# Row scalings of the norms moved from VectorE to ScalarE, their small constants to GpSimd

### Which function is being tuned?

```
# L0: rmsnorm of the attention output, ahead of the MLP
attn_out = attn_out @ out_w + out_b + residual
out = x * rsqrt(mean(x * x) + 1e-6) * postnorm_w
out = gelu(out @ mlp_w1 + mlp_b1) @ mlp_w2 + mlp_b2 + residual
# L1: layer norm ahead of the token mixing, and again ahead of the channel mixing
xa = (x - mean) * rsqrt(var + 1e-5) * ln1_w + ln1_b
sx = concat(state_row, xa[:, :-1]) - xa
...
y = (y - gm) * rsqrt(gv + 1e-5) * gn_w + gn_b      # one norm for each head
x = x + y * g @ Wo.T
xc = (x - mean) * rsqrt(var + 1e-5) * ln2_w + ln2_b
```

### Which lines change?

The multiplications by a row's scale go from VectorE's `tensor_scalar` to ScalarE's `activation` (Identity with a scale and a bias for each partition). The layer norm's form changes from (x - mean) * rstd to x * rstd + offset, with offset = -mean * rstd. GpSimd adds the epsilons and makes the offsets. The squares of the rms norm carry the factor 1/C in their scale. ScalarE's loop is unrolled by two. On TensorE, the transposes to `xc` come ahead of `decay1`.

```diff
 # TensorE
                     proj("r", 3, wr, g1)
-                    decay1(g1)
+                if c: turn_xc(g2)
+                if b: decay1(g1)
                 if a: scores_T(1, g0)
-                if c: turn_xc(g2)
 # ScalarE
+            def rms_norm(g):
+                act.wait_ge(rms_done, g + 1)
+                for t in range(TT):
+                    last = fn(nrm[:, t, :], res[:, t, :], ACT.Identity, scale=rms[:, t:t + 1])
+                last.then_inc(nrm_done, 1)
+
+            def ln_norm(i, x, dst, g):
+                act.wait_ge(offset_done[i], g + 1)
+                for t in range(TT):
+                    last = fn(dst[:, t, :], x[:, t, :], ACT.Identity, scale=rstd[:, i, t:t + 1],
+                              bias=offset[:, i, t:t + 1])
+                last.then_inc(xh_done[i], 1)
+
+            def affine(use, x, w, bias, g):
+                full(act, use, g)
+                for h in range(H):
+                    last = fn(x[:, h, :, 1:L + 1], seqs(psum(use)[:, h * T:(h + 1) * T]), ACT.Identity,
+                              scale=cols[:, w, h:h + 1], bias=cols[:, bias, h:h + 1])
+                freed(last, use)
+
+            def group_affine(g):
+                taken(act, "rstd", g)
+                for h in range(H):
+                    last = fn(z[:, h, :], z[:, h, :], ACT.Identity, scale=gn_half[:, 0, h:h + 1],
+                              bias=gn_half[:, 1, h:h + 1])
+                last.then_inc(z2_done, 1)
...
                 if a: q_out(g0); k_out(0, g0); k_out(1, g0)
+                if b: affine("xa", xa, LN1W, LN1B, g1)
+                if c: group_affine(g2)
...
                 if b: keep("k", k1[:, :, :, :], g1)
+                if c: ln_norm(1, x2, xh2, g2)
                 if a: exps(0, g0); exps(1, g0)
-                if b:
-                    keep("r", r1[:, :, :, :], g1)
-                    decay_tanh(g1)
+                if b: keep("r", r1[:, :, :, :], g1)
+                if c: affine("xc", xc, LN2W, LN2B, g2)
+                if b: decay_tanh(g1)
...
                 if b: gate_tanh(g1)
-                if a: norm_T(g0)
+                if a: rms_norm(g0); norm_T(g0)
...
-                if a: exp_table()
+                if a: exp_table(); ln_norm(0, x1[:, par, :, :], xh, g0)
 # GpSimd
             def rms_power(g):
+                pool.wait_ge(ss_done, g + 1)
+                tt(ssm[:, :], ss[:, :], eps[:, 0, :], add).then_inc(ssm_done, 1)
...
             def ln_power(i, g):
-                pool.wait_ge(vare_done[i], g + 1)
+                pool.wait_ge(mv_done[i], g + 1)
+                tt(vare[:, i, :], mv[:, i, :, 1], eps[:, 1, :], add).then_inc(vare_done[i], 1)
+                tt(less_mean[:, i, :], mv[:, i, :, 0], minus_one[:, :], mult).then_inc(vare_done[i], 1)
+                pool.wait_ge(vare_done[i], g * 2 + 2)
                 tt(rstd[:, i, :], vare[:, i, :], power[:, :], ALU.pow).then_inc(rstd_done[i], 1)
+                pool.wait_ge(rstd_done[i], g + 1)
+                tt(offset[:, i, :], less_mean[:, i, :], rstd[:, i, :], mult).then_inc(offset_done[i], 1)
 # VectorE: rms_mean, rms_norm, ln_norm, the additions of epsilon, the affine parts of
 # shifted and gated are gone; the order of what is left stays
```

More of the change, by code:

```diff
@@ L41 @@
 MIX_ORDER = (2, 1, 3, 0, 4)
-SETUP = 10
+SETUP = 13
 L1_CONST = 2
@@ L92, in build @@
         power = sb("power", [P, TT])
+        minus_one = sb("minus_one", [P, TT])
+        eps = sb("eps", [P, 2, TT])
         ones = sb("ones", [P, P], bf16)
@@ L136, in build @@
         vare, rstd = sb("vare", [P, 2, TT]), sb("rstd_ln", [P, 2, TT])
+        less_mean, offset = sb("less_mean", [P, 2, TT]), sb("offset", [P, 2, TT])
         xh, xh2 = sb("xh", [P, TT, C]), sb("xh2", [P, TT, C])
@@ L223, in build @@
         ss_done, ssm_done, rms_done, nrm_done = sem("ss_done"), sem("ssm_done"), sem("rms_done"), sem("nrm_done")
-        stat_done, mv_done, vare_done, rstd_done, xh_done, edge_done, sx_done = (
-            [sem(f"{n}{i + 1}_done") for i in range(2)] for n in ("stat", "mv", "vare", "rstd", "xh", "edge", "sx"))
+        stat_done, mv_done, vare_done, rstd_done, offset_done, xh_done, edge_done, sx_done = (
+            [sem(f"{n}{i + 1}_done") for i in range(2)]
+            for n in ("stat", "mv", "vare", "rstd", "offset", "xh", "edge", "sx"))
         xx_done = sem("xx_done")
@@ L739, in squares @@
                 for t in range(TT):
-                    last = fn(nrm[:, t, :], res[:, t, :], ACT.Square, accum_out=ss[:, t:t + 1])
+                    last = fn(nrm[:, t, :], res[:, t, :], ACT.Square, scale=C ** -0.5, accum_out=ss[:, t:t + 1])
                 last.then_inc(ss_done, 1)
+            def rms_norm(g):
[21 more added lines that the diff above has]
+                last.then_inc(z2_done, 1)
             def norm_T(g):
@@ L832, in exp_table, with both @@
                 fn(table[:, :], power[0:1, 0:1], ACT.Exp)
-            def both(g0, g1, g2):
+            def both(g0, g1, g2, par):
                 a, b, c = (g is not None for g in (g0, g1, g2))
                 if a: q_out(g0); k_out(0, g0); k_out(1, g0)
+                if b: affine("xa", xa, LN1W, LN1B, g1)
+                if c: group_affine(g2)
                 if b:
@@ L874, in _ @@
             act.wait_ge(setup, SETUP)
[L875 to L882, removed]
+            both(0, None, None, 0)
+            both(1, 0, None, 1)
+            with act.Fori(2, GROUPS - 2, 2) as i:
+                both(i, i - 1, i - 2, 0)
+                both(i + 1, i, i - 1, 1)
+            both(GROUPS - 2, GROUPS - 3, GROUPS - 4, 0)
+            both(GROUPS - 1, GROUPS - 2, GROUPS - 3, 1)
+            both(None, GROUPS - 1, GROUPS - 2, 0)
+            both(None, None, GROUPS - 1, 1)
         @blk.gpsimd
@@ L1032, in residual @@
                 freed(tt(dst, psum(use)[:, :].rearrange("p (t c) -> p t c", t=TT), x, add), use)
[L1034 to L1043, removed]
             def norm_low(g):
@@ L1076, in ln_var, with shifted @@
                 last.then_inc(mv_done[i], 1)
[L1077 to L1088, removed]
+            def shifted(i, use, x, d, g):
                 nc.vector.tensor_copy(x[:, :, :, 0].rearrange("p h b -> p (h b)"),
@@ L1091, in shifted @@
                                       ).then_inc(edge_done[i], 1)
[L1092 to L1095, removed]
                 dve.wait_ge(edge_done[i], g + 1)
@@ L1188, in gated @@
             def gated(g):
[L1189 to L1192, removed]
                 dve.wait_ge(z2_done, g + 1)
@@ L1225, in both @@
                 if b:
-                    shifted(0, "xa", xa, sx, LN1W, LN1B, g1)
+                    shifted(0, "xa", xa, sx, g1)
                     maa_in(g1)
@@ L1244, in both @@
                     mix_m(0, g1)
-                if c: ln_norm(1, x2, xh2, g2)
                 if b:
@@ L1249, in both @@
                 if c:
-                    shifted(1, "xc", xc, sc, LN2W, LN2B, g2)
+                    shifted(1, "xc", xc, sc, g2)
                     ffn_in(g2)
@@ L1261, in both @@
                 if b: scan(4, g1)
-                if a: rms_mean(g0)
                 if c: value_gated(g2)
-                if a:
-                    rms_norm(g0)
-                    if first(g0): w1_low()
+                if a and first(g0): w1_low()
                 if b: scan(5, g1)
@@ L1278, in both @@
                     widen(g1)
-                if a: mlp_out(1, x1[:, par, :, :], g0); ln_var(0, g0); ln_norm(0, x1[:, par, :, :], xh, g0)
+                if a: mlp_out(1, x1[:, par, :, :], g0); ln_var(0, g0)
             nc.vector.memset(w_sh[:, :, :, 0], 0.0).then_inc(setup, 1)
@@ L1288, in _ @@
             nc.vector.memset(power[:, :], -0.5).then_inc(setup, 1)
+            nc.vector.memset(minus_one[:, :], -1.0).then_inc(setup, 1)
+            nc.vector.memset(eps[:, 0, :], EPS0).then_inc(setup, 1)
+            nc.vector.memset(eps[:, 1, :], EPS1).then_inc(setup, 1)
             dve.wait_ge(small_w, 16 * len(SMALL))
```

### Where does the old version spend its time?

One profiled execution on the slowest core, in us unless ns is written; L12 is line 12 of the kernel. 1 busy time (PEld: TensorE's weight loads), 2 busy tenths in 40 slices (PEclk: granted clock), 3 DMA queues, 4 the chain that ended last, 5 costly groups with the idle time before them and its releaser, 6 DMA issues.

```text
span 701.4 us, 12558 instructions
## 1 busy us (share of the span) xinstructions
PE 568.2 (81%) x4984; PEld 447.1 (64%) x4984; DVE 450.5 (64%) x798; ACT 217.9 (31%) x400; POOL 263.1 (38%) x220
## 2 busy tenths in 40 slices
PE   3576898698979897989888997989798989596444
PEld 3565866576767676767667785767586777364133
DVE  2303556748694778576876789487847785539642
ACT  3124324230533143422533153404432334003001
POOL 3001046503761167206650466117620762037400
PEclk9856999799979998899979997999799999669556
DMA  8601023100402050204011230205010500031000
GB/s 304 202 2 45 1 56 75 45 0 19 105 1 68 0 119 0 67 0 105 14 27 41 43 76 0 68 2 121 1 37 1 122 1 16 0 88 33 15 1 15
DMA packets 20868, 33.97 MB, mean 48 GB/s; under 512 B 2816, under 2 KB 17248, under 8 KB 20704
## 3 DMA queue, kind: packets, MB, share of 16 engines
q1 hardware_dynamic: 20176, 33.05, 17.9%
q10 hardware_dynamic: 656, 0.43, 0.2%
HBM read 14.62 MB, written 2.10 MB: 24 GB/s over the span
## 4 chain that ended last, share of the span: by engine, by line
PE 55%; DVE 20%; issue 15%; POOL 5%; ACT 3%; DMA 1%; ACTq 0%; DVEq 0%; POOLq 0%
PE bank L340 10%; PE bank L532 5%; PE quad L462 5%; DVE prob_T L1042 4%; DVE kv L1149 4%; PE quad L492 3%; PE bank L359 3%; PE quad L404 3%; PE quad L447 3%; PE quad L503 3%; POOL kv L947 2%; PE quad L450 2%; DVE kv L1145 2%; PE quad L427 2%; PE quad L368 2%
## 5 line engine op out<-in xcount | busy, mean ns | idle before, releaser
L947 POOL TENSOR_TENSOR kv<-r,kv 128x512 f32<-128x512 f32 x64 | 98.0, 1541 | 43.2 <-DVE kv L1149 43.2
L1149 DVE TENSOR_TENSOR_SCAN kv<-w_sh,kv 128x512 f32<-128x512 f32 x64 | 98.1, 1544 | 4.5 <-ACT w_sh L778 3.4
L932 POOL TENSOR_TENSOR kv<-kv,xa 128x512 f32<-128x512 f32 x32 | 37.5, 1190 | 112.5 <-DVE kv L1114 112.4
L914 POOL TENSOR_TENSOR rstd_ln<-vare,power 128x2 f32<-128x2 f32 x16 | 11.1, 695 | 151.7 <-DVE vare L1078 151.7
L503 PE MATMUL quad<-w,prob_T 128*128 128x256 f32 x256 | 61.3, 384 | 0.0
L503 PEld LDWEIGHTS quad<-w,prob_T 128*128 128x128 f32 x256 | 46.9, 190 | 14.3 <-issue 9.2
L1059 DVE TENSOR_TENSOR x<-quad,x 128x256 f32<-128x256 f32 x16 | 6.7, 422 | 59.1 <-PE quad L503 59.1
L1114 DVE SCALAR_TENSOR_TENSOR kv<-bank,cols,sx 128x256 f32<-128x256 f32 x64 | 27.3, 478 | 26.7 <-PE bank L532 26.7
L730 ACT ACTIVATE prob_T<-quad,mask_col 128x1024 f32<-128x1024 f32 x32 | 33.9, 1110 | 29.6 <-PE quad L450 29.6
L1016 DVE TENSOR_REDUCE nmax<-quad 128x8 f32<-128x1024 f32 x32 | 37.6, 1217 | 5.2 <-PE quad L427 5.2
L754 ACT ACTIVATE prob_T<-quad,b 128x256 f32<-128x256 f32 x64 | 26.8, 470 | 42.0 <-PE quad L492 42.0
(11 more groups left out here) (188 smaller groups left out, 1336.3 us busy)
## 6 DMA issues: line engine op xcount, KB each, us to landing
kv<-v_sb SPq DMA_DIRECT2D x64, 255.5 KB, 4.5
h_T<-in_h_T SPq DMA_DIRECT2D x8, 512.0 KB, 5.0
x_tok<-in_x SPq DMA_DIRECT2D x8, 256.0 KB, 4.4
out<-o SPq DMA_DIRECT2D x8, 256.0 KB, 2.2
mask_i<-in_mask SPq DMA_DIRECT2D x8, 128.0 KB, 4.4
w<-in_w SPq DMA_DIRECT2D x1, 1024.0 KB, 10.2
sel<-in_sel SPq DMA_DIRECT2D x1, 512.0 KB, 7.7
rows<-in_rows ACTq DMA_DIRECT2D x1, 384.0 KB, 4.8
```

Source lines behind the costliest of these rows:

```text
L947: tt(states, r1[:, :, :, :].rearrange("p h b l -> p (h b) l"), states, mult).then_inc(rs_done, 1)
L1149: nc.vector.tensor_tensor_scan(states, w_sh[:, :, :, :].rearrange("p h b l -> p (h b l)"), states, 0.0, mult, add).then_inc(state_done, 1)
```

### How long did it take before?

| | before |
|---|---|
| median time | 704.4 us |
| the profiled execution's own time | 703.34 us |
| its span | 701.4 us |
| TensorE busy | 568.2 us (81%) |
| VectorE busy | 450.5 us (64%) |
| ScalarE busy | 217.9 us (31%) |
| GpSimd busy | 263.1 us (38%) |
| granted TensorE clock, mean | 0.874 |
| granted clock from 336.0 to 344.5 us | 1.00 |
| granted clock from 354.4 to 357.2 us | 0.50 |
| granted clock from 357.2 to 372.0 us | 0.86 |

### What was predicted before the run?

Each step of about 75 us was taken as bound by TensorE's list. Seven seams added 35 us, longer chains in the last steps about 3, the first rms norm gave back about 3: 739 us, 8 times in 10 between 719 and 757.

### Did it help?

The edit cost 2.1% of the run time.

The changed kernel takes 719.83 us (median of 4 runs, 718.77 to 722.1); the kernel before, beside it, 705.46 us. The ratio is 1.0211, with a 95% interval from 1.0172 to 1.025: slower, by 14.4 us in the medians. The ratios here go by the fast runs alone and are not the quotients of the medians shown. The profiled execution took 719.52 us, with a span of 717.7 us (before 701.4 us).

What follows compares the result with a forecast made beforehand.

Steps and rivals of the forecast that it cites:

- The rms norm gains nothing: At the rms norm: ScalarE's shorter scalings stand behind the gate's tanh, so the norm ends near 354.35 us again, no gain.
- gave back about 3 us: At the first rms norm, with no gate ahead: the shorter scaling gives back about 3 us, once.
- The seam: Between two steps: the longer norm and the later copies move the scores by their whole sum, 3.5 us.
- 1.0 for the longer chain: First layer norm at the seam: GpSimd's four operations instead of one, additions and products at half a power, about 1.0 us more.
- 2.5 for the copies: ScalarE's list at the seam: query and key copies wait for the norm, `xa` behind them, 2.5 us more.
- The clock: TensorE at the seam: 3.5 us more idle time lowers its clock to 1.2 GHz at times, about 1.5 us a step.
- The count: Whole run: seven seams at 5.0 us each make 35 us.
- VectorE's relief counts for nothing: VectorE loses some 75 us of work, mostly where TensorE is busy without it; counted as no gain.

### Why was the prediction right in its sign and too large in its size?

The kernel was forecast slower, at 739 us; it is slower, at 719.83 us, 14.4 us above the kernel before instead of about 35.

**The main cause of the outcome, as forecast.** ScalarE works its list in order, and the change put the first layer norm ahead of the copies of queries and keys. They and the scaling to `xa` then wait for the norm, and TensorE waits for them. With only that norm moved behind the query copy and the first key copy, all else as changed, the kernel took 706.6 us, a ratio of 1.0014 to the kernel before (0.9974 to 1.0054). With the norm and the scaling to `xa` given back to VectorE it took 703.55 us; in the kernel before, with only these two moved to ScalarE, it took 723.55 us. In a steady step the place of the norm makes 2.13 of the 3.51 us lost (78.65 against 76.52 us); the other 1.38 us stay with the longer chain of the norm and with a fall of the clock in every second step. That the total is level all the same is mostly due to the start: with the norm moved, the second norm of the run is reached 3.85 us earlier than in the kernel before.

**Where the size went wrong.** The forecast made 35 us of seven seams at 5.0 us, 3.5 for later scores and 1.5 for the clock. The profiled spans differ by 16.3 us (717.7 and 701.4 us). The five steady steps lost 17.5 us and not 25, because the scores move by 2.25 us and not 3.5. The first and the last seam, counted at 10 us, cost nothing in the end: with all that surrounds them they come to -1.2 us. The next parts take the steps one by one.

**The rms norm gains nothing: right in the steady steps.** The forecast said that the shorter scaling would stand behind the gate's tanh and end no earlier. The scaling fell from 3.73 to 0.89 us and stands there, and TensorE's wait for it is 1.48 us against 1.58. The forecast also gave back about 3 us once, in the first step. That came in the second: there the gate's tanh was over before the scale was ready, and TensorE's wait ahead of the norm's transposes fell from 5.92 to 2.81 us. In the first step the way from the residual sum to these transposes fell only from 5.39 to 4.05 us, and the product of attention weights and values had begun 1.44 us later in that run (43.08 instead of 41.64 us), so that nothing was left of it.

**The seam: the step that failed in size.** The forecast said that the scores move by the whole sum of 3.5 us, 1.0 for the longer chain and 2.5 for the copies. Measured, the scores come 2.25 us later (10.20 us behind the norm's sums instead of 7.95).
- The chain was longer by 0.89 us (2.62 instead of 1.73 us from the sums to the norm's end). GpSimd's three new operations took about 0.2 us each, less than the half of a power (0.35 us) that was forecast. ScalarE's two scalings took 1.09 us, where VectorE's had taken 0.73; the forecast added nothing for that.
- The copies cost 1.81 us (2.84 instead of 1.03 us from the norm's end to `xa`), not 2.5. ScalarE's operations run into one another: the copy of the queries starts 0.09 us ahead of the norm's end, the key copies 0.12 us ahead of its end, `xa` 0.13 us ahead of theirs, and the two key copies take 1.27 us together, not 0.69 us twice. And the time before was taken from the transposes' start (0.9 us), where the norm's end was needed (1.03 us).
- VectorE had 0.42 us of slack: before, it waited that long for TensorE's turned group norm ahead of the value banks (at 384.08 us). The forecast passed it over. 0.89 + 1.81 - 0.42 = 2.28 us.

**The clock: right in kind, near in size.** The forecast let the longer wait bring the clock down, for about 1.5 us a step. Behind the start of the scores the mean granted clock fell from 1.00 to 0.72, and the way to the first mixing product took 5.75 us instead of 4.14; with only the norm moved, steps with and without this fall differ by 1.6 us. In the last of the five steady steps and at the seam behind it the clock stayed at 0.50 for longer, and the way took 6.90 us instead of 4.06. That the longer wait is what brings the fall is not shown as a rule: with only the norm moved, the wait was 2.11 us as before the change, and the clock fell in every second step. The Trainium skill, in TensorE: Matmul & The Clock Gate, section "What's actually happening", says that an idle TensorE falls back to 1.2 GHz; the trace agrees: 0.72 is the mean of the six microseconds behind a wait of 3.54 us, which hold 0.50 (1.2 GHz, from 397.50 to 400.50 us) and 1.00 (2.4 GHz, from 401.00 us on).

**The count: the other step that failed.** The forecast took seven seams at 5.0 us each. The five steps between the second and the seventh norm grew by 3.51 us each, 17.5 us in all. The seam's 2.25 us and the clock's 1.85 us (the mean of four falls of 1.6 us and one of 2.84) make 4.1, so some 0.6 us came back later in the step, which no run takes apart. The first seam moved the scores by 1.8 us, but the clock behind them was at 0.72 in both kernels, so no fall was added. Up to the second norm the kernel was even 1.2 us ahead, through the rms norm of the second step. At the end the clock moved: the last step with attention grew by 6.6 us, and the step behind it shrank by 6.9 us. In a stretch at the start of that last one the granted clock is 0.83 (626 to 646 us), where the kernel before had 0.50 (603 to 623 us); why is not shown. That the last seam cost nothing goes with the clock there, which the forecast had not weighed. The terms -1.2, 17.5, 6.6, -6.9 and, for the rest of the run, 0.3 make the 16.3 us by which the span grew.

**VectorE's relief counts for nothing: right in the steady steps.** The forecast took some 75 us of work off VectorE; its busy time fell by 53.3 us (the scans took 13.4 us longer, 111.5 against 98.1; the rest of the difference is not taken apart). With the first layer norm and the scaling to `xa` given back to VectorE and all else as changed, a step takes 75.12 us, against 75.14 before.

### What carries over to other kernels?

Before work is moved to an engine that looks idle, read what stands behind the new place in that engine's list. An operation that waits for a late result holds back everything behind it, and work that ran for free in that wait lands on the path. If it has to move, let it wait in the list behind all that is ready earlier: here that one move was worth 13.2 us between medians (719.83 to 706.6). Add to a wait that grows at TensorE what the clock may take: it was 1.6 us beside a delay of 2.25 us. And do not multiply one step's loss by the number of steps without a look at the first and the last ones: here they came to nothing.

### What did the runs show of the hardware that was not expected?

- The clock can differ between steps that look alike: with only the first layer norm moved in ScalarE's list, TensorE waited 2.11 us ahead of the scores in four steps one after the other, and the mean granted clock of the six microseconds behind it was 1.00 and 0.72 in turn. What decides between them is not shown.
- VectorE's scans became slower when other work of VectorE went away, with a mean of 1754 ns instead of 1544. In the kernel before, GpSimd's long subtraction (350.56 to 352.93 us) ran beside VectorE's rms scaling, which took 3.73 us (from 350.62 us on). In the changed kernel the scaling is gone, and in six steps a scan meets the subtraction instead:

```profile
359.94 2.67 POOL L947 TENSOR_TENSOR h_lo<-h_T,h_hi 128x1024 fp32r<-128x1024 f32 x1
...
360.41 3.27 DVE L1168 TENSOR_TENSOR_SCAN kv<-w_sh,kv 128x512 f32<-128x512 f32 x1
```

  The scan takes 3.27 us and ends 1.07 us behind the end of GpSimd's operation (363.68 and 362.61); the scan at 367.92 us, with nothing beside it, takes 1.23 us. It is no single case: of the 64 scans of the changed kernel 35 start while a `tensor_tensor` of GpSimd is running, and 33 of these end 1.08 us behind the end of that operation; the other 29 take 1.22 us in the mean. So the scan seems to do next to nothing until GpSimd is through. The Trainium skill, in SBUF — State Buffer, section "Who interferes with whom", says that a VectorE instruction with two inputs in SBUF contends with a GpSimd instruction that reads SBUF, and calls the port pair that the two engines share an exclusive lock; these pairs agree.
- A scaling on ScalarE with both scale and bias from columns is dearer than the 0.42 us taken from other rows: two of 128x256 took 1.09 us. The Trainium skill, in ScalarE: Activation LUTs, section "What ACT_TABLE_LOAD costs", gives 186 ns and 0.833 ns a column, 93 ns more for each such operand, and an overlap of 93 ns; the estimate by it is 1.08 us for the two (585 + 585 - 93 ns), and the trace agrees.
